# Four-layer graph network: ScalarE's order of work in the first layer, and an earlier fourth column and first product in the third

**Profile.** The page is one execution under the profiler, slowest core; times in us unless marked ns, Lnnn a source line. Parts: engine busy times, 40 slices in busy tenths (PEclk is TensorE's granted clock), DMA queues, the critical chain, the costliest instruction groups (busy, mean ns, idle before and its releaser), DMA issues.

```text
span 3334.8 us, 55379 instructions
## 1 busy us (share of the span) xinstructions
PE 2691.4 (81%) x16042; PEld 2151.5 (65%) x16042; DVE 2674.5 (80%) x5692; ACT 1336.6 (40%) x2368; POOL 2236.7 (67%) x2308
## 2 busy tenths in 40 slices
PE   5608999999999606999999997888568888989882
PEld 5606887787877505989898884555335665666661
DVE  8856999798999739999999986888636888888883
ACT  0004665565665304666666663545202221212120
POOL 0167777777777367887777764556416777777774
PEclk8556999899999857999999998999758999989896
DMA  3031111111111122211111113434202121211111
GB/s 119 9 111 19 19 19 19 32 19 33 19 34 17 35 75 63 28 30 30 29 27 31 31 17 85 120 111 119 81 2 47 34 56 44 45 50 39 50 33 25
DMA packets 152637, 150.39 MB, mean 45 GB/s; under 512 B 61663, under 2 KB 134597, under 8 KB 149372
## 3 DMA queue, kind: packets, MB, share of 16 engines
q1 hardware_dynamic: 85628, 126.25, 12.7%
q0 software_dynamic: 66944, 23.48, 6.9%
HBM read 119.56 MB, written 30.02 MB: 45 GB/s over the span
## 4 chain that ended last, share of the span: by engine, by line
PE 24%; DVE 23%; POOL 23%; issue 19%; DMA 7%; ACT 3%; DVEq 1%; POOLq 0%; ACTq 0%; SPq 0%
POOL gat L665 18%; PE p_ends L1976 7%; DMA gat<-table,istage 5%; DVE prod L1519 3%; PE p_pair L2056 3%; PE p_pair L2178 3%; DVE stat_m L1169 2%; POOL last_rows L724 2%; DVE wide L1578 2%; DVE wide L1589 2%; DVE stat_m L1505 2%; POOL starts L714 2%; PE p_ends L2069 1%; DVE onehot L1078 1%; DVE onehot L1151 1%
## 5 line engine op out<-in xcount | busy, mean ns | idle before, releaser
L665 POOL DMA_INDIRECT gat<-table,istage x1750 | 1838.0, 1050 | 551.5 <-issue 459.1
L1976 PE MATMUL p_ends<-onehot,stat_m 128*112 128x448 bf16 x4000 | 944.6, 389 | 21.6 <-DVE onehot L1151 10.2
L1976 PEld LDWEIGHTS p_ends<-onehot,stat_m 128*112 128x112 bf16 (+1 forms) x4000 | 872.2, 305 | 74.5 <-issue 54.2
L1151 DVE TENSOR_SCALAR onehot<-iota_lo,lstage 128x448 bf16<-128x448 f16 x1000 | 333.9, 347 | 66.5 <-PE p_ends L1976 66.2
L860 ACT ACTIVATE hid<-p_pair,b1c 128x512 f32<-128x512 f32 x200 | 126.7, 684 | 496.1 <-PE p_pair L2316 496.1
L665 POOL DMA_INDIRECT gat<-table2f,istage x200 | 199.9, 999 | 150.8 <-ACT wide L983 97.9
L795 ACT ACTIVATE ea<-iota_lo,lstage 128x448 f16<-128x448 f16 x200 | 122.1, 658 | 294.2 <-PE p_ends L1976 229.3
L2056 PEld LDWEIGHTS p_pair<-w,hid 128*128 128x128 f32 x1600 | 204.1, 200 | 41.1 <-issue 40.2
L2178 PE MATMUL p_pair<-stat_m,tabs 112*112 112x512 f16 x800 | 195.1, 388 | 36.3 <-ACT stat_m L977 21.6
L2338 PE MATMUL p_pair<-w2t,hid 128*128 128x256 f32 x800 | 211.2, 410 | 9.7 <-DVEq L1873 9.5
L2056 PE MATMUL p_pair<-w,hid 128*128 128x32 f32 x1600 | 210.6, 282 | 0.0
(11 more groups left out here) (338 smaller groups left out, 5386.8 us busy)
## 6 DMA issues: line engine op xcount, KB each, us to landing
onehot<-digits_t SPq DMA_DIRECT2D x100, 336.0 KB, 3.8
gat<-table,istage POOLq DMA_INDIRECT x1750, 2.4
running<-wide SPq DMA_DIRECT2D x15, 1280.0 KB, 4.7
stat_m<-starts SPq DMA_DIRECT2D x10, 1600.0 KB, 6.4
onehot<-digits_t SPq DMA_DIRECT2D x50, 224.0 KB
stat_m<-digits_t SPq DMA_DIRECT2D x50, 178.5 KB
packed<-digits_t SPq DMA_DIRECT2D x25, 336.0 KB, 4.4
stat_m<-digits_t SPq DMA_DIRECT2D x25, 336.0 KB
```

The lines of the kernel that those rows point to most:

```text
L665: pool.indirect_dma_start(row(s, t, d), None, table, bass.IndirectOffsetOnAxis(istage[:, s, d, t:t + 1], 0)).then_inc(landed[s], 16)
L1151: row = v.tensor_scalar(onehot_row(4, g, 0, k), iota_lo[0:EP, :], lstage[:, s, 0, t:t + 1], None, ALU.is_equal)
L1976: last = te.matmul(acc, masks[:, s, q, :, g * og + k], onehot_row(ring, g, d, k), start=False, stop=False, skip_group_check=True)
```

**Starting point.**

| what | value |
|---|---|
| time, median of 3 | 3335.1 us (3333.64 to 3335.51) |
| the profiled execution | 3336.81 us, its span 3334.8 us |
| PE busy | 2691.4 us (81%) |
| DVE busy | 2674.5 us (80%) |
| ACT busy | 1336.6 us (40%) |
| POOL busy | 2236.7 us (67%) |
| mean granted TensorE clock | 0.886 |
| chain that ended last, by engine | PE 24%, DVE 23%, POOL 23%, issue 19%, DMA 7%, ACT 3% |
| chain, largest line | POOL gat L665 18% |

**Computes.**

```python
edge_index = jnp.stack([src, dst])
h = jnp.maximum(_layernorm(x), 0.0)
x = x + L0(h, edge_index, W1, b1, W2, b2)        # first layer
h = jnp.maximum(_layernorm(x), 0.0)
x = x + L1(h, src, dst, edge_weight)             # second layer
h = jnp.maximum(_layernorm(x), 0.0)
x = x + L2(h, edge_index, 0, W_gcn, W1, b1, W2, b2)   # third layer
h = jnp.maximum(_layernorm(x), 0.0)
x = x + L3(h, edge_attr_16, W1, b1, W2, b2, root, edge_index)

def L0(x, edge_index, W1, b1, W2, b2):
    xs, xd = x[src], x[dst]
    # reflection(a, b) = relu([a, b] @ W1.T + b1) @ W2.T + b2, householder(v) = I - 2 v v' / |v|^2
    F_s = householder(reflection(xs, xd)); F_d = householder(reflection(xd, xs))
    L_sd = -jnp.einsum('eki,ekj->eij', F_s, F_d)
    msg_s = coef[:, None] * jnp.einsum('eij,ej->ei', L_sd, xd)
    msg_d = coef[:, None] * jnp.einsum('eji,ej->ei', L_sd, xs)
    return relu(x - segment_sum(msg_s, src) - segment_sum(msg_d, dst))

def L2(xx, edge_index, ...):
    h = xx @ W_gcn.T
    agg = segment_sum(h[row] * norm[:, None], col) + h * (dis * dis)[:, None]
    return xx + relu(agg @ W1.T + b1) @ W2.T + b2
```

**Modification.** In the first layer `pack` no longer runs behind `parts0`. It waits instead for a new semaphore, `s_xfree`, which VectorE raises when the two subtractions that read the packed ends have ended. The half from `wide` is packed first, then the gathered half, and the edge roots `rs`, which VectorE reads until the message is complete, are copied in a step of their own (`roots`) behind `parts0`; that step also frees the gathered buffer. In the third layer VectorE builds all three of its columns ahead of the second mask, and TensorE makes the next chunk's first product ahead of the fold of this chunk's second unit.

```diff
                 def pack(i, s):
                     act.wait_ge(s_gat[0][s], (i + 1) * ((CT - PT[0]) * 16))
                     act.wait_ge(s_put_in[0], 2 * i + s + 2)
-                    nc.scalar.activation(packed[:, s, :, 0, :], gat[:, s, :, 0:C], ACT.Copy)
+
+                    act.wait_ge(s_xfree, 2 * i + s + 1)
+                    nc.scalar.activation(packed[:, s, :, 1, :], wide[:, bass.ds(i * (2 * CT) + s * CT, CT), :], ACT.Copy)
+                    nc.scalar.activation(packed[:, s, :, 0, :], gat[:, s, :, 0:C], ACT.Copy).then_inc(s_packed, 1)
+
+                def roots(s):
+
                     nc.scalar.activation(rs[:, s, :], gat[:, s, :, C], ACT.Copy).then_inc(s_gfree[0], 1)
-                    nc.scalar.activation(packed[:, s, :, 1, :], wide[:, bass.ds(i * (2 * CT) + s * CT, CT), :],
-                                         ACT.Copy).then_inc(s_packed, 1)
...
                     pack(i, s)
+                    if behind:
+                        parts0(chunk - 2, (0,))
+                    roots(s)
                     hidden0(s, chunk)
...
                 with act.Fori(0, PAIRS - 2) as j:
-                    parts0(2 * j + 1, (0,))
                     ahead0(j + 1, 1, 2 * j + 3)
-                    parts0(2 * j + 2, (0,))
                     ahead0(j + 2, 0, 2 * j + 4)
...
                 step(v.tensor_tensor(m[:, :, 1, :], xs, mt[:, :, 0, :], ALU.subtract), 9)
+                dve.sem_inc(s_xfree, 1)
...
                     keep_high(2, s, chunk, 0)
                     if more:
-                        columns(2, i_next, 1 - s, chunk + 1, (0, 1))
+
+                        columns(2, i_next, 1 - s, chunk + 1, range(B - 1))
                     keep_high(2, s, chunk, 1)
-                    if more:
-                        columns(2, i_next, 1 - s, chunk + 1, (2,))
                     keep_high(2, s, chunk, 2)
...
                     pick(2, s, chunk, 2)
-                    fold_unit(2, s, chunk, 1)
                     if more:
                         pick(2, 1 - s, chunk + 1, 0)
+                    fold_unit(2, s, chunk, 1)
                     fold_unit(2, s, chunk, 2)
```

More of the change, by code:

```diff
@@ L312, in gnn_program @@
         s_split0 = sem("s_split0")
+        s_xfree = sem("s_xfree")
         s_far0 = sem("s_far0")
@@ L920, in sorted_order @@
                 put_in0(1, 1)
+                act.sem_inc(s_xfree, 2)
                 pack(0, 0)
+                roots(0)
                 hidden0(0, 0)
@@ L925, in sorted_order @@
                 ahead0(0, 1, 1, behind=False)
-                parts0(0, (0,))
                 ahead0(1, 0, 2)
                 with act.Fori(0, PAIRS - 2) as j:
-                    parts0(2 * j + 1, (0,))
                     ahead0(j + 1, 1, 2 * j + 3)
-                    parts0(2 * j + 2, (0,))
                     ahead0(j + 2, 0, 2 * j + 4)
-                parts0(CHUNKS - 3, (0,))
                 ahead0(PAIRS - 1, 1, CHUNKS - 1, more=False)
```

**Predicted.** The prediction took GpSimd's gathers to bound the first layer (gain 0) and a cycle through VectorE's last column and TensorE's product the third (gain 13 us). So 3335.1 - 13 = 3322 us, range 3312 to 3333.

**After the run.** About level: a run takes 0.45% less time than it did.

The changed kernel takes 3320.67 us (median of 6 runs, 3317.72 to 3324.33) against 3335.31 us for the kernel before in the same rounds (6 runs, 3333.4 to 3339.34): ratio 0.9955, 95% interval 0.9943 to 0.9968, that is 14.6 us less. The profiled execution has a span of 3320.0 us (3334.8 before).

A forecast was written before the change was run, and what follows sets the result against it.

The forecast's parts named there:

- the forecast 13 us: Third layer: a chunk takes 6.15 instead of 6.45 us, 0.3 us less in some 45 of 50 chunks, or 13 us.
- the cycle that was cut: Third layer: column, product, mask, two columns, mask, column; period 6.56 us, about 6.34 the chunk before; both moves cut it.
- TensorE's own three products and folds: Third layer: a cycle that remains, three times product and fold at 1.97 us each, 5.9 us a chunk.
- ScalarE's ring: Third layer: last fold to end of ScalarE's column 3.7 us, hand-over 0.2, product 1.8, two folds 0.4, together 6.1 us.
- the gathers set this layer: First layer: GpSimd is full, 140.87 + 144 x 0.3 is 184 us; packing waits longer, gain 0 within a few us.
- The way to the other side: First layer: VectorE's masks slow one more gather in each of 30 chunks, costing 22 us, giving 3344 us; slower 0.06.

**Why the prediction was right, and where a size was off.**

The kernel gained 14.6 us (3335.31 to 3320.67 us). The main cause is the third layer: VectorE's last column and TensorE's next first product were moved up together, which shortened a plain chunk there from 6.44 to 6.14 us. The layer fell from 481.6 to 466.5 us; 11.9 us of that lie in its chunks, and about 3.5 us behind them, where TensorE was granted a higher clock for a few microseconds. With these two moves alone the kernel took 3322.9 us, ratio 0.9956, the same as the whole change.

**The forecast was 3322 us, from 3312 to 3333.** The measured time is 1.3 us from it. The mechanism held in both layers, but being this close is in part luck: the chunks gave a little less than the forecast 13 us, and two things that the forecast did not have moved by 3.5 us each in opposite directions: the stretch behind the third layer's chunks got shorter and the second layer longer.

**Third layer, the cycle that was cut.** A chunk's first product needs three one-hot columns from VectorE. The forecast read a cycle: last column, next chunk's first product, its mask, two columns, the second mask, last column; it said that this would give way once both moves were made. The runs show that it needs both. With VectorE's columns alone moved up the kernel took 3337.96 us (ratio 1.0003): the product then stood, in TensorE's order, behind a fold (the matmuls that sum a masked product) that waited for the second mask, which now ended later, 6.45 us a chunk. With TensorE's order alone it took 3335.98 us (ratio 1.0): the product waited for the late column as before, 6.44 us on average. Each order held the other in place. That neither move would do alone was not in the forecast; it was worked out from the trace afterwards and then measured.

**Third layer, what limits next.** Two cycles were forecast to take over: TensorE's own three products and folds, 5.9 us, and ScalarE's ring (copy the folded rows, build its column in two passes, product, folds), 6.1 us. So 6.15 us was expected for a chunk, and 6.02 and 6.26 us alternate in the profile, 6.14 on average. Every first product starts 0.11 to 0.14 us behind the end of ScalarE's column. TensorE is idle ahead of it for 0.21 to 0.24 us in the longer step, so ScalarE's ring sets that one, as forecast. In the shorter step TensorE is not idle either (its third product ends at 2189.53 us and the next starts at 2189.52): there the two cycles tie at 6.02 us.

**Third layer, the size.** The forecast took 0.3 us in 45 of 50 chunks, 13.5 us, written as 13; the layer lost 15.1 us. The gain per chunk was right. The count was slightly too high: only 41 steps from chunk to chunk are plain and together lost 12.2 us (263.0 to 250.8), while the eight steps beside a scan took 86.0 and 86.3 us. The forecast had no term for what lies behind the chunks, and TensorE's clock changed there: from the last mask to the next layer's table the kernel took 114.2 us before and 110.7 us after. One group of 56 matmuls took 10.66 us at a granted clock of 0.50 before and 7.89 us after, 3 us of it at 0.99; in all three profiles with both moves it took 7.8 to 7.9 us, in the other five 10.66 us. Why the clock rises there only with both moves is open.

**First layer, no gain.** The forecast was that the gathers set this layer, because GpSimd's 140.87 us busy and 144 issue gaps of 0.3 us fill a stretch of 180 us, so a shorter ScalarE loop would only wait longer for rows. That sum is 184 us, 4 us too many: only 134 of the 144 instructions are gathers, and the ten copies of indices between them have shorter gaps (0.16 us behind them, none ahead); with these the stretch is full. With the packing's new order alone the kernel took 3334.81 us, ratio 0.9997 with an interval from 0.9985 to 1.0009. The loop did get shorter, 15.86 us from packing to packing where it was 16.52 us, and ScalarE's waits for gathered rows went from 17.7 to 34.8 us between 400 and 1180 us; averaged over 46 steps with all their waits, a chunk took 17.36 us before (305.61 to 1103.94 us) and 17.32 us after (304.63 to 1101.16); all the packings run from 252 to 1104 us, not from 339. With two of the 13 gathers of each chunk left out, the kernel before took 3313.53 us and the changed one 3267.65 us: 45.9 us between them, in their profiles 30.5 us in the first layer and 14.8 us in the third. So the first-layer part of the change is worth 30 us, and all of it is hidden behind the gathers. That the kernel before itself loses 24 us (3337.82 to 3313.53) when gathers are left out shows the same from the other side.

GpSimd's rows and the waits belong together here. A gather is busy for 0.95 us, yet lands 2.4 us after its issue (median), and ScalarE waits for the landing. The Trainium skill, "Perfetto Trace Analysis", section "DMA Instruction — SWDGE (GPSIMD)", says that the profiler ends such an instruction when the descriptors are written and not when the data has moved; this case's trace agrees, with 0.95 against 2.4 us. The section "What 'DMA-bound' means" of the same page of the Trainium skill counts a kernel as DMA-bound when the issuing engine's track is solid with DMA instructions. This case's trace agrees once the gaps are counted in: GpSimd is busy for only 78% of the stretch in the first layer, but each gather of 0.95 us is followed by the next 0.30 us later. The DMA engines moved 26 GB/s from 660 to 840 us and were busy for 15% of that stretch on average, so neither bytes nor the DMA engines were short.

**The way to the other side** was that VectorE's masks would stretch more gathers (from 0.95 to 1.7 us each), as the loop's phase moved. It did not come: GpSimd was busy for 140.86 us with 144 instructions in the same stretch, 140.87 us before, and the first layer took 1050.2 us (1052.2 before).

**What stays open.** The second layer, whose code is unchanged, took 828.6 us in the profile after and 825.1 us before. This goes with what happens in the first layer: with that layer as before the second took 825.1 to 826.3 us in four profiles, and with the packing's new order or with gathers left out it took 828.3 to 828.6 us in the other four, 828.3 us with the new packing alone. The reason was not found.

**What to carry to other kernels.**

When one engine's work stands behind a late input and another's behind its program order, list every cycle that passes through the step: moving one order may gain nothing (ratios 1.0003 and 1.0 here) where moving both gains the difference to the next cycle (0.3 us a chunk). Before crediting a stage's whole gain to a change, count it step by step: here 3.5 of 15.1 us lay behind the chunks, most of them from TensorE's clock. Add the issue gaps to an engine's busy time before calling it idle: GpSimd at 78% busy in a stretch was full, and a loop made 0.66 us a chunk faster beside it gained nothing. To learn what a hidden change is worth, take away part of the limit and compare the two kernels again.

**What the runs showed of the hardware.**

Three things were not expected. First, some of the first layer's pauses do not depend on the gathers: with two gathers fewer in each chunk, packings that follow each other at 16.53 us are 28.07 us apart once (632.24 to 660.31 us), and in the changed kernel with two fewer 28.11 us (622.40 to 650.51 us), beside a few gaps of 18 to 22 us. In both kernels all such pauses together add about 18 us to 45 chunks (762.4 - 45 x 16.54, and 731.5 - 45 x 15.86). The two long ones fall on a lower granted clock of TensorE. In the first of these kernels:

```profile
632.00:640.00 8.00, 5.84 (x25) 3.27 (x24) 5.85 (x15) 2.70 (x7) 4.82 (x6) 0.81 0.07 8
640.00:660.00 20.00, 20.00 (x70) 16.08 (x69) 11.50 (x37) 7.40 (x15) 6.89 (x7) 0.50 0.12 13
```

TensorE is busy for all of the 20 us at clock 0.50, and eight matmuls of 448 columns that took 2.00 us at full clock just before (626.79 us) take 3.31 us (651.86 us). In the second kernel the clock is 0.50 too, from 627.3 to 654.6 us. Not every gap of 18 to 22 us falls on a lower clock, and what lowers it is open. With all gathers in place GpSimd goes on through shorter pauses of this kind (in the kernel before the packings at 610.91 and 631.62 us are 20.71 us apart, at a clock of 0.50 from 611 to 621 us) and ScalarE's loop catches up, so they cost less than they look.

Second, the clock also gave something back, behind the third layer's chunks: 56 matmuls of 32 columns took 10.66 us at a granted clock of 0.50 and 7.89 us where 3 us of them ran at 0.99. The change does not touch this group's work, and still its time fell by 2.8 us in each profile with both of the third layer's moves.

Third, ScalarE's loop in the third layer has two lengths, 6.02 and 6.26 us, in turn. In the longer one ScalarE's column starts 0.48 us after the copy of the folded rows (2179.70 to 2180.18 us), in the shorter one 0.24 us after it (2185.96 to 2186.20); the profile calls 0.15 us of that issue. This shows in every second chunk, before the change too, and the loop in the program holds two chunks: the longer distance follows the copy with which the loop's body ends. That the step back to the start of the loop is the cause fits, and no run isolates it.
